# First graph convolution of a GNN kernel: transposed key order, one carry matmul a tile, deeper one-hot rings, and moved steps

## The chip, the cores and the metric

The kernel runs on one core of a Trainium2 chip. The metric is device time in microseconds (us); lower is better.

## The reference

The inputs are 6250 nodes with 128 features, 106250 edges sorted by destination, and 128 features per edge. Two graph convolutions with symmetric degree normalisation are followed by a message-passing layer; only the first convolution is touched by the change.

```python
def _gcn_conv(x, W, b, src, dst, n_nodes):
    h = x @ W
    norm = dinv[s] * dinv[d]                # dinv = rsqrt(degree)
    msgs = h[s] * norm[:, None]
    out = jax.ops.segment_sum(msgs, d, num_segments=n_nodes)
    return out + b
...
h = jnp.maximum(_layernorm(x, axis=-1), 0.0)
x = x + _L0_gnn_ref(h, ...)                 # two convolutions, relu between
h = jnp.maximum(_layernorm(x, axis=-1), 0.0)
x = x + _L1_gnn_ref(h, ...)                 # messages relu([x[src], e] @ W_msg + b), mean, update, layernorm
```

## The kernel before

The edges are cut into 104 supertiles of 1024 edges, each of 8 tiles of 128. The supertiles form 13 periods of 8. In each period five supertiles (40 tiles, t = 0 to 39) are handled **densely** and three are **gathered**.

- *Gathered*: GpSimd fetches the rows of the node table by indirect DMA, eight to a supertile (L616); TensorE sums them with one-hot matmuls (`aggregate`, L1173), and VectorE adds the sum to `acc` at a base that it holds in a register (`add_gather`).
- *Dense*: an edge's source is split into `src % 128` and `src // 128` (50 values, `HB`). Destinations of sorted edges are close together, so a tile's lie in a window of 12 (`WT`). For a tile T, VectorE makes three one-hots (`tile`): `lo_oh` (128), `key_oh` (600 = 50 x 12, the pair of `src // 128` and place in the window) and `carry_oh` (50: edges of the tile that belong to the next tile's first node). TensorE (`build`) multiplies them into a count matrix 128 x 600 in PSUM, in two halves of 300 columns, each in a bank of its own, since a bank holds 512. There are two such windows, `windows[T % 2]`. ScalarE copies the window as bf16 into a strip, 128 x 50 x 320, at an offset that it loads into a register (L836, L848). The strip of a whole period is applied in the next period: 49 blocks x 3 parts = 147 matmuls of 320 columns (`apply`, L1156), spread over the tiles from `FROM` = 3 on by `reach`. VectorE adds the result to `acc` (`add_dense`). Each strip is also stored to DRAM for the second convolution (SyncE), at the end of its period.

The key of an edge is `src_hi * 12 + place` (L1473), so a window's columns have `src_hi` outside and the place inside, and the carry's columns, place 0, lie 12 apart in both halves: two matmuls of 25 columns.

The rings: `key_oh` and `carry_oh` have KR = 4 buffers, `lo_oh` LR = 5. VectorE waits before tile T until tile T - 4 is built. The engines run their streams in the order in which they are written; semaphores join them. Between the tiles stand other steps at fixed tile numbers: one-hots for the gathered supertiles at 8, 16 and 24; `add_gather` at 1, 20 and 32; `add_dense` and `load_bases` at 2, each with a register load (L1643, L1633); the zero fill of the strip's last 44 columns at 10 (L1667), for which ScalarE waits at tile 20. From the fourth period on a chunk of four blocks of the second layer is worked in between (n = q - 3): `second_z`, `second_relu`, `second_mm`, `second_part0`, `second_rest`, `second_part1`, `second_part2`, `second_own`, one after the other across VectorE, ScalarE and TensorE.

The second convolution reads the strips back and applies them again, with its gathers beside; the message loop follows.

## Time and profile before

| | |
|---|---|
| median of 3 runs | 2385.19 us (2381.02 to 2386.4) |
| profiled execution | 2386.69 us |
| its span | 2384.8 us |
| TensorE busy | 1749.3 us (73%), mean granted clock 0.824 |
| TensorE weight load busy | 1448.2 us (61%) |
| VectorE busy | 1132.2 us (47%) |
| ScalarE busy | 834.4 us (35%) |
| GpSimd busy | 1396.0 us (59%) |

A busy share is a mean over stages that have different limits: in the profile's 40 slices GpSimd is at 5 tenths and less in slices 6 to 15 and at 7 for most of slices 16 to 40. So a stage is read by itself, by what its engines wait for. PE is TensorE, PEld its weight load, DVE VectorE, ACT ScalarE, POOL GpSimd; a q behind it is the engine's queue.

### The profile page before, as it was taken

What the parts mean: (1) busy time and instruction counts of PE and PEld (TensorE: products, weight loads), DVE (VectorE), ACT (ScalarE), POOL (GpSimd) and SP (SyncE); (2) the same over time, 40 slices, a digit from 0 to 9 for tenths busy, and PEclk for the clock granted to TensorE, in tenths of its full rate; (3) what the DMA queues carried; (4) which work ended last, traced back from release to release, by engine and by line L of the source; (5) the groups of instructions that cost most, each with busy time, mean ns of one, the idle gap of its engine ahead of it and who ended that gap; (6) DMA issues with size and microseconds to landing.
All of it is one profiled execution on the core that took longest, in us unless ns stands there. A gap on an engine that the chain in (4) does not pass through costs nothing.

```text
span 2384.8 us, 42825 instructions
## 1 busy us (share of the span) xinstructions
PE 1749.3 (73%) x13649; PEld 1448.2 (61%) x13649; DVE 1132.2 (47%) x4217; ACT 834.4 (35%) x1724; POOL 1396.0 (59%) x1477
## 2 busy tenths in 40 slices
PE   2995888888888847888887476666766576667674
PEld 2994556565556635666665466665666576557664
DVE  3846766776777611333333233443343434433443
ACT  1647666666666610111110122222222222222222
POOL 0001754445535207777774677777777777777775
PEclk9986898999899978899998687777777777777776
DMA  3003454334534384777773853343433344333441
GB/s 80 1 0 103 147 181 149 131 131 149 189 124 136 112 304 157 243 261 261 260 262 103 244 151 106 110 110 101 115 110 106 105 109 114 109 102 106 110 110 46
DMA packets 237230, 330.71 MB, mean 139 GB/s; under 512 B 27842, under 2 KB 202417, under 8 KB 233697
## 3 DMA queue, kind: packets, MB, share of 16 engines
q1 hardware_dynamic: 172260, 208.45, 26.1%
q0 software_dynamic: 56576, 115.96, 17.9%
q10 hardware_dynamic: 8188, 3.92, 0.7%
q8 instruction: 84, 1.38, 0.2%
q14 instruction: 122, 0.99, 0.1%
HBM read 249.28 MB, written 78.95 MB: 138 GB/s over the span
## 4 chain that ended last, share of the span: by engine, by line
POOL 34%; PE 28%; issue 18%; DMA 6%; DVE 6%; ACT 4%; DVEq 2%; ACTq 0%; SPq 0%; POOLq 0%
POOL gbuf L645 26%; PE banks L1156 11%; POOL gbuf L616 8%; PE banks L1145 5%; DMA gbuf<-table,idx_ring 4%; PE banks L989 3%; ACT arena L848 2%; PE banks L1173 2%; DMA arena<-in_src 1%; DVEq L1633 1%; PE banks L1288 1%; PE banks L1149 1%; PE banks L1013 1%; PE banks L1308 1%; DVE unit L1543 0%
## 5 line engine op out<-in xcount | busy, mean ns | idle before, releaser
L616 POOL DMA_INDIRECT gbuf<-table,idx_ring x624 | 599.9, 961 | 678.2 <-ACT idx_ring L823 406.9
L645 POOL DMA_INDIRECT gbuf<-table,idx_ring x832 | 790.6, 950 | 293.1 <-issue 246.9
L1156 PE MATMUL banks<-arena 128*128 128x320 bf16 x3822 | 637.7, 310 | 7.5 <-issue 5.1
L848 ACT ACTIVATE arena<-banks 128x600 f32 x520 | 376.5, 724 | 209.0 <-PE banks L1149 139.8
L1156 PEld LDWEIGHTS banks<-arena 128*128 128x128 bf16 x3822 | 348.7, 100 | 131.4 <-issue 7.8
L1288 PE MATMUL banks<-oh,gbuf 128*128 128x75 f32 x1664 | 264.0, 316 | 219.9 <-ACT gbuf L939 219.3
L1288 PEld LDWEIGHTS banks<-oh,gbuf 128*128 128x128 f32 x1664 | 247.9, 231 | 230.9 <-issue 230.9
L1308 PE MATMUL banks<-w_edge,arena 128*128 128x128 f32 x1664 | 287.3, 343 | 103.7 <-ACT arena L929 103.4
L1795 DVE TENSOR_TENSOR gbuf<-banks,gbuf 128x512 f32<-128x512 f32 x208 | 141.4, 690 | 446.2 <-DMA gbuf<-table,idx_ring 411.3
L1308 PEld LDWEIGHTS banks<-w_edge,arena 128*128 128x128 f32 x1664 | 266.5, 252 | 131.9 <-issue 94.4
L1145 PE MATMUL banks<-key_oh,lo_oh 128*128 128x300 bf16 x1040 | 238.1, 316 | 94.6 <-DVE carry_oh L1619 74.6
L939 ACT ACTIVATE gbuf<-gbuf 128x512 f32<-128x512 f32 x208 | 128.8, 629 | 357.4 <-DVE gbuf L1795 357.4
L929 ACT ACTIVATE arena<-banks 128x512 f32<-128x512 f32 x208 | 118.5, 596 | 321.9 <-PE banks L1298 277.8
L1616 DVE TENSOR_SCALAR key_oh<-iota_key,hi_key 128x600 bf16<-128x600 f16 x520 | 196.9, 379 | 0.0
L1759 DVE TENSOR_SCALAR oh<-iota_w,rel_col 128x75 f32<-128x75 f32 x832 | 174.8, 283 | 36.7 <-issue 36.2
L1145 PEld LDWEIGHTS banks<-key_oh,lo_oh 128*128 128x128 bf16 x1040 | 87.7, 102 | 163.7 <-DVE carry_oh L1619 108.7
L1615 DVE TENSOR_SCALAR lo_oh<-iota_key,lo_key 128x128 bf16<-128x128 f16 x520 | 138.9, 267 | 92.7 <-PE banks L1149 47.5
L1298 PE MATMUL banks<-ident,arena 128*128 128x128 f32 x832 | 159.4, 357 | 22.8 <-DMA arena<-in_edge_attr 20.5
L1298 PEld LDWEIGHTS banks<-ident,arena 128*128 128x128 f32 x832 | 140.8, 197 | 23.9 <-DMA arena<-in_edge_attr 13.4
L1149 PEld LDWEIGHTS banks<-carry_oh,lo_oh 128*128 128x128 bf16 x1014 | 107.3, 106 | 42.8
L1629 DVE TENSOR_SCALAR oh<-iota_w,rel_col 128x75 bf16<-128x75 f32 x624 | 130.1, 281 | 2.5 <-ACT acc L794 0.9
L1619 DVE TENSOR_SCALAR carry_oh<-iota_carry,carry_key 128x50 bf16<-128x50 f16 x507 | 127.6, 252 | 0.0
(193 smaller groups left out, 1425.3 us busy)
## 6 DMA issues: line engine op xcount, KB each, us to landing
arena<-in_edge_attr SPq DMA_DIRECT2D x104, 512.0 KB
strips_dram<-arena SPq DMA_DIRECT2D x13, 4000.0 KB
arena<-strips_dram SPq DMA_DIRECT2D x13, 4000.0 KB, 14.1
gbuf<-table,idx_ring POOLq DMA_INDIRECT x1456, 2.6
table<-arena SPq DMA_DIRECT2D x12, 384.0 KB, 4.5
table<-split_buf SPq DMA_DIRECT2D x12, 384.0 KB, 2.7
arena<-table SPq DMA_DIRECT2D x12, 384.0 KB, 5.8
dinv_bc<-dinv_dram SPq DMA_DIRECT2D x12, 256.0 KB, 8.1
```

Of the source, the lines that this page charges most:

```text
L616: pool.indirect_dma_start(out=G_split[:, u, j, :], out_offset=None, in_=split_tables[ph], in_offset=bass.IndirectOffsetOnAxis(ap=idx_ring[ ...
L645: pool.indirect_dma_start(out=G[:, u, j, :], out_offset=None, in_=msg_table, in_offset=bass.IndirectOffsetOnAxis(ap=idx_ring[:, u, j:j + 1 ...
L848: act.activation(strips[q % 2][:, :, bass.ds(off, WT)].rearrange("p (a h) w -> p a h w", a=2), windows[T % 2].rearrange("p a (h w) -> p a ...
L1145: last = pe.matmul(win[:, a, :], lo_oh[:, T % LR, :], key_oh[:, T % KR, a * HH * WT:(a + 1) * HH * WT], start=True, stop=t == 0)
L1156: last = pe.matmul(bank[:, 0:WS], splits[:, h, part, :], strip[:, h, :], start=h == 0 and part == 0, stop=h == HI - 1 and part == PARTS - 1)
L1288: last = pe.matmul(banks[6 + u % 2][:, 0:W], G[:, u, j, :], oh[:, u % 2, j, :], start=j == 0, stop=j == TILES - 1)
L1298: last = pe.transpose(banks[half][:, k * P:(k + 1) * P], edges[:, u, 4 * half + k, :], ident[:, :])
L1308: last = pe.matmul(banks[2 + 2 * (u % 2) + half][:, k * P:(k + 1) * P], edgeT[:, half, k * P:(k + 1) * P], w_edge[:, :], start=True, stop= ...
L1615: dve.tensor_scalar(lo_oh[:, T % LR, :], iota_key[:, 0:P], lo_key[:, q, r, j:j + 1], None, ALU.is_equal)
L1616: last = dve.tensor_scalar(key_oh[:, T % KR, :], iota_key[:, :], hi_key[:, q, r, j:j + 1], None, ALU.is_equal)
L1759: last = dve.tensor_scalar(row, iota_w[:, :, 0:W // WR], rel, None, ALU.is_equal)
L1795: dve.tensor_tensor(rows, q3(banks[2 + 2 * (u % 2) + half]), rows, ALU.add).then_inc(s_msum, 1)
```

## The change

1. The key becomes `place * 50 + src_hi`: a window's columns have the place outside. The halves are places 0 to 5 and 6 to 11, the carry's 50 columns are the first 50 of half 0, and one matmul of 50 columns stands between the two key matmuls. ScalarE's copy reads the window with a step of 50 and writes the same strip addresses.
2. KR 4 to 6, LR 5 to 8.
3. The bases of a period, eight registers in two sets, are loaded at tile 22 of the period before; `add_dense` takes its base from a register.
4. `add_gather` moves from tile 1 to 4, `add_dense` from 2 to 5, `FROM` from 3 to 5.
5. The zero fill goes from VectorE to GpSimd, behind the gathers of the period's second supertile.
6. The steps of the second layer move to later tiles.
7. In the second convolution the bases are loaded at a period's end for the next.

```diff
-    HH = HB // 2
+    WH = WT // 2
+    NH = HB * WH
-        KR, LR = 4, 5
+        KR, LR = 6, 8
-        windows = [pairs[n][:, :, 0:HH * WT] for n in range(2)]
+        windows = [pairs[n][:, :, 0:NH] for n in range(2)]
...
+                        if ph == 0 and u == 1:
+                            q = m // GS
+                            if q == 0:
+                                pool.wait_ge(s_relcol, 1)
+                            if q >= 2:
+                                pool.wait_ge(s_applied, q - 1)
+                                pool.wait_ge(s_strip_st[q % 2], 16 * (q // 2))
+                            pool.memset(strips[q % 2][:, :, TAIL_COL:WS], 0.0).then_inc(s_tail, 1)
...
-                        act.activation(strips[q % 2][:, :, bass.ds(off, WT)].rearrange("p (a h) w -> p a h w", a=2),
-                                       windows[T % 2].rearrange("p a (h w) -> p a h w", w=WT), ACT.Copy).then_inc(s_moved, 1)
+                        act.activation(strips[q % 2][:, :, bass.ds(off, WT)].rearrange("p h (a w) -> p h a w", a=2),
+                                       windows[T % 2].rearrange("p a (w h) -> p h a w", h=HB), ACT.Copy).then_inc(s_moved, 1)
...
                     for a in range(2):
-                        last = pe.matmul(win[:, a, :], lo_oh[:, T % LR, :], key_oh[:, T % KR, a * HH * WT:(a + 1) * HH * WT],
-                                         start=True, stop=t == 0)
-                    if t:
-                        for a in range(2):
-                            last = pe.matmul(win[:, a, :].rearrange("p (h w) -> p h w", w=WT)[:, :, 0], lo_oh[:, (T - 1) % LR, :],
-                                             carry_oh[:, T % KR, a * HH:(a + 1) * HH], start=False, stop=True)
+                        last = pe.matmul(win[:, a, :], lo_oh[:, T % LR, :], key_oh[:, T % KR, a * NH:(a + 1) * NH],
+                                         start=True, stop=t == 0 or a == 1)
+                        if t and a == 0:
+                            last = pe.matmul(win[:, 0, 0:HB], lo_oh[:, (T - 1) % LR, :], carry_oh[:, T % KR, :],
+                                             start=False, stop=True)
...
-                FROM = 3
+                FROM = 5
...
-            dve.scalar_tensor_tensor(key_f, srchi_f, float(WT), rel_f, ALU.mult, ALU.add).then_inc(s_keyrow, 1)
+            dve.scalar_tensor_tensor(key_f, rel_f, float(HB), srchi_f, ALU.mult, ALU.add).then_inc(s_keyrow, 1)
...
-                def load_bases(q):
-                    dve.load(bases, base_row[0:1, PER * q + DS:PER * q + PER])
+                def load_bases(k):
+                    dve.load(bases[k % 2], base_row[0:1, PER * (k % NPER):PER * (k % NPER) + PER])
+                    dve.reg_mov(dense_base[k % 4], bases[k % 2][0])
...
-                    base = dve.value_load(base_row[0:1, PER * (k % NPER):PER * (k % NPER) + 1], min_val=0, max_val=N - 1)
+                    base = dve.snap(dense_base[k % 4], min_val=0, max_val=N - 1)
```

The tile numbers of the steps, before and after:

| step | engine | before | after |
|---|---|---|---|
| add_gather of the last period | VectorE | 1 | 4 |
| add_dense | VectorE | 2 | 5 |
| load_bases | VectorE | 2 | 22 |
| second_z, second_rest, second_part2 | VectorE | 3, 12, 18 | 6, 19, 27 |
| second_relu, part0, part1, own | ScalarE | 5, 11, 15, 28 | 7, 13, 19, 34 |
| second_mm, second_own | TensorE | 8, 24 | 10, 31 |
| first apply | TensorE | 3 | 5 |

VectorE before, in the fourth period at tiles 1 to 3 (TENSOR_LOAD is a register load; the TENSOR_TENSOR rows are the adds of a gathered and of the dense sum):

```order
L1638 TENSOR_TENSOR acc<-acc,banks 128x75
L1615 TENSOR_SCALAR lo_oh<-iota_key,lo_key 128x128
L1616 TENSOR_SCALAR key_oh<-iota_key,hi_key 128x600
L1619 TENSOR_SCALAR carry_oh<-iota_carry,carry_key 128x50
L1643 TENSOR_LOAD base_row
L1643 ISA x2
L1645 ISA
L1645 TENSOR_TENSOR acc<-acc,banks 128x320
L1633 TENSOR_LOAD base_row
L1615 TENSOR_SCALAR lo_oh<-iota_key,lo_key 128x128
```

VectorE after, at tiles 4 to 6 of such a period:

```order
L1650 TENSOR_TENSOR acc<-acc,banks 128x75
L1625 TENSOR_SCALAR lo_oh<-iota_key,lo_key 128x128
L1626 TENSOR_SCALAR key_oh<-iota_key,hi_key 128x600
L1629 TENSOR_SCALAR carry_oh<-iota_carry,carry_key 128x50
L1657 ISA
L1657 TENSOR_TENSOR acc<-acc,banks 128x320
L1625 TENSOR_SCALAR lo_oh<-iota_key,lo_key 128x128
```

Both register loads are gone from this place, and it stands three tiles later.

TensorE before, at the start of the second period: the gathered sum of tile 39 (L1173), tiles 0 to 3 (L1145 keys, L1149 carries) and the first apply matmuls (L1156):

```order
L1173 MATMUL banks<-oh,gbuf 128x75 x24
L1145 MATMUL banks<-key_oh,lo_oh 128x300 x4
L1149 MATMUL banks<-carry_oh,lo_oh 128x25 x2
L1145 MATMUL banks<-key_oh,lo_oh 128x300 x2
L1149 MATMUL banks<-carry_oh,lo_oh 128x25 x2
L1145 MATMUL banks<-key_oh,lo_oh 128x300 x2
L1149 MATMUL banks<-carry_oh,lo_oh 128x25 x2
L1156 MATMUL banks<-arena 128x320 x3
```

TensorE after, at the same place, tiles 0 to 5 (where two key matmuls stand together, the second of one tile and the first of the next meet):

```order
L1182 MATMUL banks<-oh,gbuf 128x75 x24
L1155 MATMUL banks<-key_oh,lo_oh 128x300 x3
L1158 MATMUL banks<-carry_oh,lo_oh 128x50
L1155 MATMUL banks<-key_oh,lo_oh 128x300 x2
L1158 MATMUL banks<-carry_oh,lo_oh 128x50
L1155 MATMUL banks<-key_oh,lo_oh 128x300 x2
L1158 MATMUL banks<-carry_oh,lo_oh 128x50
L1155 MATMUL banks<-key_oh,lo_oh 128x300 x2
L1158 MATMUL banks<-carry_oh,lo_oh 128x50
L1155 MATMUL banks<-key_oh,lo_oh 128x300 x2
L1158 MATMUL banks<-carry_oh,lo_oh 128x50
L1155 MATMUL banks<-key_oh,lo_oh 128x300
```

One carry matmul of 50 columns stands for two of 25, and the apply matmuls begin two tiles later.

GpSimd after, in the first periods (each 24 are the gathers of three supertiles; before there is no MEMSET between them):

```order
L617 DMA gbuf<-table,idx_ring 128x384 x16
L628 MEMSET arena 128x50x44
L617 DMA gbuf<-table,idx_ring 128x384 x24
L628 MEMSET arena 128x50x44
L617 DMA gbuf<-table,idx_ring 128x384 x24
```

The fill stands behind the gathers of the period's second supertile and ahead of the third's.

## Rows read from the trace of the kernel before

**Rows 1.** Stages: us, busy of PE, PEld, DVE, ACT, POOL, clock, DMA share, GB/s.
```profile
224.70:264.30 39.60, 30.25 (x228) 20.34 (x229) 31.01 (x141) 29.32 (x42) 30.05 (x31) 0.61 0.32 89
264.30:306.10 41.80, 38.04 (x381) 26.58 (x379) 32.41 (x147) 28.56 (x43) 31.08 (x32) 0.96 0.51 166
306.10:349.10 43.00, 38.01 (x381) 26.92 (x378) 32.33 (x147) 28.87 (x43) 23.02 (x25) 0.92 0.45 154
349.10:835.70 486.60, 411.09 (x3957) 287.65 (x3956) 346.08 (x1535) 315.71 (x501) 219.58 (x225) 0.92 0.42 144
835.70:893.30 57.60, 26.12 (x207) 19.16 (x203) 8.05 (x23) 7.67 (x20) 0.00 (x0) 0.76 0.85 310
```

**Rows 2.** POOL's groups behind 893.4 and 1284 us: busy, mean ns | idle before.
```profile
L616 POOL DMA_INDIRECT gbuf<-table,idx_ring x312 | 296.2, 949 | 186.1 <-issue 93.2 <-DMA table<-split_buf 91.4 <-PE banks L1173 1.2
...
L645 POOL DMA_INDIRECT gbuf<-table,idx_ring x832 | 790.6, 950 | 293.1 <-issue 246.9 <-DMA kept_a<-pair 39.9 <-DVEq L1784 4.3
```

**Rows 3.** ACT's copies from PSUM: 349.1 to 835.7 us first, then before 255.
```profile
L848 ACT ACTIVATE arena<-banks 128x600 f32 x400 | 290.4, 726 | 171.9 <-PE banks L1149 119.9 <-ACT arena L848 39.0 <-PE banks L1145 8.7
...
L712 ACT ACTIVATE unit<-banks 128x512 f32<-128x512 f32 x13 | 7.7, 596 | 29.5 <-PE banks L1000 29.5
...
L667 ACT ACTIVATE src_col<-banks 128x416 int32<-128x416 f32 x2 | 0.9, 519 | 1.7 <-PE banks L977 1.7
```

**Rows 4.** Waits from 349.1 to 835.7 us: total us, times, longest us.
```profile
ACT arena L848 <- PE banks L1149: 119.9, 123, 4.3
...
PE banks L1145 <- DVE carry_oh L1619: 68.1, 24, 4.5
...
DVE unit L1543 <- ACT split_buf L783: 38.1, 10, 4.4
...
DVE lo_oh L1615 <- issue: 28.1, 10, 2.9
...
DVE acc L1645 <- issue: 7.5, 10, 1.0
```

**Rows 5.** PE in one period, start and length in us; then DVE's register load, ns.
```profile
550.57 0.68 PE L1145 MATMUL banks<-key_oh,lo_oh 128*128 128x300 bf16 x2 [4.23 <-DVE carry_oh L1619]
...
551.93 0.71 PE L1145 MATMUL banks<-key_oh,lo_oh 128*128 128x300 bf16 x2
...
564.26 0.43 PE L1145 MATMUL banks<-key_oh,lo_oh 128*128 128x300 bf16 x2 [2.36 <-DVE carry_oh L1619]
...
L1633 DVEq TENSOR_LOAD <-base_row x26: 753/1244/2827, 215.3 to 1265.4; - x26
```

**Rows 6.** From the chain that ended last, 800 to 812 us: start, us.
```profile
802.08 0.89 PE banks L1088 x8
802.97 0.26 PE banks L1145 x2
803.22 0.05 PE banks L1149 x2
803.27 0.82 PE banks L1156 x6
...
811.85 0.85 PE banks L1173 x24
```

**Rows 7.** ACT's copies, tiles 20 to 22 of the first period, and one later.
```profile
243.88 0.67 ACT L848 ACTIVATE arena<-banks 128x600 f32 x1 [0.19 <-ACT arena L848]
244.72 0.84 ACT L848 ACTIVATE arena<-banks 128x600 f32 x1 [0.17 <-ACT arena L848]
245.73 0.67 ACT L848 ACTIVATE arena<-banks 128x600 f32 x1 [0.17 <-ACT arena L848]
...
275.59 0.84 ACT L848 ACTIVATE arena<-banks 128x600 f32 x1 [1.74 <-issue]
```

**Rows 8.** POOL: the second supertile's last gather, and a fill before the loop.
```profile
244.04 0.96 POOL L616 DMA_INDIRECT gbuf<-table,idx_ring  x1 [0.30 <-issue]
...
L592 POOL MEMSET acc<- 128x960 bf16 x1 | 0.9, 892 | 0.0
```

45 lines of the change are left out of this document (21 added, 24 removed).

## The prediction, made before the changed kernel was run

> **What bounds the kernel now.** I read the stages first [rows 1]: five stretches cut at events of the scalar engine's copies. The first convolution runs from 224.7 to 835.7 us, a changeover follows until 893.3 us, and everything after that is the second convolution and the message loop. Then I asked what each stage waits for. Behind 893.3 us GpSimd issues 312 and then 832 indirect gathers [rows 2]: in the second convolution 296.2 us busy plus 93.2 us of issue gaps is 389 of its 391 us, that is 1.25 us a gather without a stop; in the message loop 832 x 1.25 = 1040 us. So no edit to TensorE, VectorE or ScalarE shortens what lies behind 893.3 us, save a little in the 40 us between the two loops. The change is decided in the first 669 us, and nearly all in the thirteen periods of 40 tiles.
>
> The ten periods with second-layer work take (835.7 - 349.1) / 10 = 48.7 us each [rows 1, 3]. No engine is full: TensorE 411 of 487 us, VectorE 346, ScalarE 316, GpSimd 220. Their waits [rows 4] are a ring: TensorE waits 68.1 us in 24 waits for VectorE's one-hots, ScalarE 119.9 us for TensorE, VectorE 38.1 us in 10 waits for ScalarE's `split_buf` and 28.1 us in 10 waits for "issue". The places are two per period [rows 5]. At tile 3 TensorE has stood 4.23 us: VectorE has first waited for the last gathered sum, then loaded two sets of bases into registers, of which one alone takes up to 2.83 us there, beside the store of the last strip. At tile 13 TensorE has stood 2.36 us: VectorE sat at `second_rest`, 3.8 us on average [rows 4], because ScalarE makes its input only after its own copy of tile 11. Four one-hot buffers cover neither. After each stop the clock is low: matmul groups start 1.36 us apart (550.57 to 551.93), where at the full clock a tile with three apply matmuls takes 0.26 + 0.05 + 0.41 = 0.72 us [rows 6].
>
> **The floor under these stops** is ScalarE's copy of a tile: 726 ns on average [rows 3] and 0.17 us before the next starts, so 0.90 us a tile; single ones start 0.84 or 1.01 us apart [rows 7]. TensorE's own work per tile is less: two 300-column matmuls 0.26, two carries 0.05, six apply matmuls 0.82, so 3.7 of them 0.50, together 0.81 us [rows 6].
>
> **Part by part.**
> 1. *Ring of 6, two loads out of tile 2, sums at tiles 4 and 5, `second_rest` at 19.* At the period's start VectorE still waits for the sum of tile 39, but it now waits with tiles 0 to 4 made and not 0 and 1. Behind it stand two adds and one tile, at most 0.87 us (all of VectorE's 346 us over 400 tiles), and no load. TensorE meanwhile has five tiles, which ScalarE's pace makes 4.5 us long. The 4.23 us stop should go. What is late next there is ScalarE's copy. At `second_rest` VectorE now comes when tile 13 is built, and ScalarE makes its input right behind its copy of tile 13: a wait of about 2 us with up to six tiles in hand, 5 us. The 2.36 us stop should go too. The eight-register load at tile 22 falls behind the store of the strip; the same load takes 0.75 us at least and 1.24 us at the median of the run [rows 5], and the ring covers it, as at tile 2 it does not.
> 2. *Carry.* Two 25-column matmuls take 0.05 us, 0.025 us each; one of 50 columns costs at least the 50/300 of a 0.13 us matmul, 0.02 us, and at most what it replaces. I take 0.025 us saved a tile, 1.0 us a period, but only where TensorE and not ScalarE is late, a third of the tiles: 0.3 us. The Trainium skill ("PSUM — Partial Sum Buffer", Specifications) says that a non-contiguous access pattern slows matmuls significantly. By that rule the strided carries would be dear and the change worth more; the row of 0.05 us for two shows no such cost.
> 3. *FROM 3 to 5.* The same 147 apply matmuls over 35 tiles instead of 37. Tiles 0 to 4 cost ScalarE's 0.90 each, the others stay near it: 0.26 + 0.03 + 4.2 x 0.137 = 0.86 us.
> 4. *The copy's new read order.* It reads PSUM with a step of 50 elements and writes the same strip addresses. Nothing in this trace reads just so. The nearest rows are copies that step over 128 elements (L667) [rows 3]: 416 elements in 519 ns against 596 ns for 512 contiguous ones. The 96 elements between them make 77 ns, 0.80 ns each, as much as any element costs, so the step is free. The other bound: the copy becomes longer; see the rivals on the copy. The durations of today's copies go with the strip offset that the inputs give: 0.67 to 0.70 us, but 0.81 to 0.85 where the offset modulo 8 is 5 or 7 (both in [rows 7]). The write order decides this, and it stays.
> 5. *The zero fill of the strip's tail on GpSimd.* It leaves VectorE's stream of tiles, which is no limit. On GpSimd 960 elements took 892 ns [rows 8], so 2200 take 2.0 us. GpSimd needs 24 x 1.25 + 2 = 32 us of a period of over 40, so its gathers stay in time. Only in the first period is it late: the gathers of the second supertile end at 245.0 us, so the fill ends near 247.4, and ScalarE, which waits for it at tile 20, is there at 243.9 [rows 7, 8]. That costs 3.5 us once. The Trainium skill ("SBUF — State Buffer", Who interferes with whom) says that a GpSimd operation and a VectorE operation in a two-port mode lock each other out. By that rule VectorE would also stand up to 2 us a period; the ring covers that, so the sum would be the same.
>
> **The new period.** Forty copies at 0.894: 35.8. Three gathered sums of 0.85 on TensorE [rows 6], of which 0.05 is hidden by the second window: 2.4. The second layer's eight matmuls, 0.89, and its own sums on TensorE, about as much, less the slack of the second window: 1.2. ScalarE's other work is (315.7 - 290.4) / 10 = 2.5 us [rows 1, 3], of which the 0.17 us gaps that it fills go off: 1.7. Tiles with six apply matmuls, 1.12 against 0.90, in part caught up: 0.3. Low clock behind the thin tiles 0 to 4: 1.0 (between 0 and 3 tiles x 0.5 = 1.5; in the first period, which has no apply work, the granted clock is 0.61 [rows 1]). Carry: -0.3. Sum 42.1 us, against 48.7: 6.6 x 10 = 66 us. The periods from 264.3 and 306.1 have no second-layer work: 39.2 instead of 43.0, and 40.9 instead of 41.8, where ScalarE's stand of 1.74 us at its own load of offsets [rows 7] stays: 4.7 us. First period: -3.5. Changeover: the dense add on which the last apply waits loses its own load, up to 1.0 us [rows 4]; the same in the 39.9 us between the two gather loops [rows 2], about 1 us. Total 66 + 4.7 - 3.5 + 2 = 69 us. The profiled execution took 2386.7 us (2384.8 span and 1.9 around it), 1.5 over the median of 2385.2. Prediction **2317 us**.
>
> **Rivals.**
> - *ScalarE at its floor* (chance 0.14). The sums hide behind the copies and the clock stays up: 35.8 + 1.7 + 1.9 = 39.4 us a period. 9.3 x 10 + 8 = 101 us less: 2286. For it: TensorE's work per tile is below ScalarE's. Against: a gathered sum holds TensorE 0.85 us at once [rows 6], and only two windows stand between the engines.
> - *The stops come back smaller* (0.12). VectorE's waits for the sums of tiles 15, 27 and 39 and for `second_rest` follow so closely that the ring is never full, and TensorE stands 2 us once a period and then runs slow for 1.4 us: 45.5 us, 32 + 2 us less, 2353. For it: VectorE has 34.6 us of work in 42. Against: five tiles at ScalarE's pace, 4.5 us, are longer than the longest of those waits now, 4.4 us [rows 4].
> - *The copy pays for its runs of six* (0.08). The output is now written as two runs of six elements per row. If each run is handled by itself, all copies could take the 0.84 us of today's long ones: 0.116 x 520 = 60 us back, 2377. The Trainium skill ("SBUF — State Buffer", Door 1) gives 16-byte lines whose crossing costs; the long copies at offsets 5 and 7 agree, as the run of twelve then touches three lines, those at offset 6, three lines too, do not.
> - *Slower: the copy's strided read is dear* (0.06). Every element then comes from another place of PSUM. The gain of 69 us is 0.133 us a copy; above 0.86 us a copy the change loses. At twice the 0.8 ns per element the 600 elements cost 0.48 us more: 520 x 0.48 - 69 = +180 us, 2567. Against it stand the two rows of part 4.
> - *Nothing happens* (0.02): the stops have another cause, 2385.
>
> **Numbers.** Forecast 0.58 with 2295 to 2340 of its own. The range takes in the floor and the returned stops: 2283 to 2356; outside are the last three rivals, 0.16, and a little below. 0.2% of this kernel, 5 us, is about what a measurement can tell from no change. Faster 0.91, same 0.03, slower 0.06.
>
> **What will show it.** In the profile after, between 349 and some 770 us: periods of 42 us; VectorE's one-hots as TensorE's releaser for under 10 us in all instead of 68; ScalarE busy or in its own 0.17 us gaps for over 85% of a period; the copy still at 0.72 us on average; the granted clock over 0.95; one wait of ScalarE for GpSimd's fill near 244 us. Behind the changeover 312 and 832 gathers at 1.25 us as now. I am wrong if the copy's duration moved, if TensorE still stands at tiles 3 to 6, or if the second convolution's GpSimd row shows a new wait.

## The result and the profile after

| | before | after |
|---|---|---|
| median of 4 runs | 2383.11 us (2379.91 to 2386.4) | 2301.38 us (2298.64 to 2303.93) |
| ratio, 95% interval | | 0.9657 [0.9638, 0.9676] |
| profiled execution, its span | 2386.69, 2384.8 us | 2298.64, 2296.6 us |
| VectorE busy, mean granted clock | 1132.2 us, 0.824 | 1143.3 us, 0.841 |

The change takes 82 us off; forecast were 68, as 2317 us. The stages first, cut at the same events as [rows 1]; the columns are the same (us, busy and count of PE, PEld, DVE, ACT, POOL, then the granted clock, the DMA share, GB/s):

```profile
225.30:268.00 42.70, 29.56 (x190) 15.81 (x191) 34.30 (x144) 29.33 (x42) 32.76 (x34) 0.57 0.30 84
268.00:306.70 38.70, 36.02 (x341) 24.90 (x339) 32.56 (x146) 28.55 (x43) 30.00 (x31) 0.99 0.51 169
306.70:345.40 38.70, 35.86 (x341) 24.67 (x338) 33.42 (x147) 28.90 (x43) 26.37 (x27) 1.00 0.51 179
345.40:756.30 410.90, 375.82 (x3570) 266.15 (x3568) 349.60 (x1515) 315.35 (x501) 238.57 (x236) 0.99 0.50 171
756.30:812.20 55.90, 26.08 (x206) 19.15 (x202) 8.14 (x23) 7.59 (x19) 0.00 (x1) 0.75 0.87 320
```

The ten periods with second-layer work went from 48.7 to 41.1 us each, the two ahead of them from 41.8 and 43.0 to 38.7, the first from 39.6 up to 42.7, the changeover from 57.6 to 55.9. ScalarE's busy time hardly moved (315.7 and 315.4 us in the ten periods): what went is waiting. VectorE's busy time rises by 11 us although the fill has left it (before, 13 fills of 0.98 us): in the run with the fill back on VectorE it is 1129.9 us, for the reason shown there. The waits of those ten periods, to be read beside [rows 4] (total us, times, longest us):

```profile
ACT arena L857 <- ACT arena L857: 46.0, 257, 0.6
ACT arena L857 <- PE banks L1155: 45.9, 82, 1.1
PEld banks L1155 <- issue: 40.7, 83, 0.9
PEld banks L1155 <- DVE carry_oh L1629: 29.0, 54, 1.5
PE banks L1155 <- ACT arena L857: 28.4, 59, 1.2
DVE acc L1650 <- PE banks L1182: 27.4, 17, 2.1
DVE lo_oh L1625 <- PE banks L1155: 20.7, 45, 0.7
PE banks L1155 <- DVE carry_oh L1629: 5.3, 14, 0.7
```

TensorE waited 68.1 us for VectorE's one-hots before and 5.3 now; ScalarE waited 119.9 us for TensorE and waits 45.9. TensorE now waits for ScalarE (28.4 us). ScalarE is busy (315.4 us) or in its own short gaps between copies (46.0 us) for 88% of these periods. ScalarE's copies themselves are what they were, 727 ns against 726 in [rows 3]:

```profile
L857 ACT ACTIVATE arena<-banks 128x600 f32 x400 | 290.8, 727 | 96.5 <-ACT arena L857 46.0 <-PE banks L1155 45.9 <-issue 1.8
```

**Two new stands** show in the copies. The first is the forecast one, at tile 20 of the first period, first ScalarE, then GpSimd:

```profile
243.61 0.67 ACT L857 ACTIVATE arena<-banks 128x600 f32 x1 [0.17 <-ACT arena L857]
247.69 0.67 ACT L857 ACTIVATE arena<-banks 128x600 f32 x1 [3.41 <-POOL arena L628]
```
```profile
245.63 1.95 POOL L628 MEMSET arena<- 128x2200 bf16 x1
```

The second was not in my sum. It is in every later period, between the copies of tiles 7 and 8; this is one of the ten periods. Behind it is the row of the register load (L845) at 515.7 us, its duration in ns (minimum, median, maximum), and that of all its 49 loads of the ten periods:

```profile
515.64 0.67 ACT L857 ACTIVATE arena<-banks 128x600 f32 x1 [0.19 <-PE banks L1155]
516.21 0.71 ACT L782 ACTIVATE unit<-unit,b_col 128x512 f32<-128x512 f32 x1
517.85 0.68 ACT L857 ACTIVATE arena<-banks 128x600 f32 x1 [0.93 <-issue]
```
```profile
L845 ACTq TENSOR_LOAD <-offset_row x1: 1920/1920/1920, 515.7 to 515.7; - x1
...
L845 ACTq TENSOR_LOAD <-offset_row x49: 538/547/1982, 352.0 to 747.6; - x49
```

ScalarE loads eight strip offsets into registers ahead of tiles 0, 8, 16, 24 and 32. The strip's store is issued at a period's start, here by SyncE at 508.42 us, and takes 13.1 us at the median (last column of the list of DMAs):

```profile
508.42 0.32 SPq L521 DMA_DIRECT2D strips_dram<-arena  x1
```
```profile
strips_dram<-arena SPq DMA_DIRECT2D x13, 4000.0 KB, 13.1
```

At tile 8 it is still under way, and the load takes 1.92 us instead of 0.55. Before, the 49 loads of the same kind in these periods took 550 ns at most: TensorE's stop at tile 3 had carried the load of tile 8 to 13.1 us behind the store's issue (361.2 and 348.1 us in the fourth period). After, it begins 7 us behind it (515.7 and 508.4 us).

### The profile page after: what moved, and what is told of

Read it like the earlier page. It is cut to its first block, busy times and chain, and to the rows that moved or that the text cites. A ratio compares the mean times of both kernels' runs of the same rounds, so it can differ in the third digit from the quotient of the medians.

```text
span 2296.6 us, 41796 instructions
## 1 busy us (share of the span) xinstructions
PE 1689.6 (74%) x13142; PEld 1398.9 (61%) x13142; DVE 1143.3 (50%) x4204; ACT 833.8 (36%) x1724; POOL 1419.0 (62%) x1490
## 4 chain that ended last, share of the span: by engine, by line
POOL 40%; PE 21%; issue 20%; DMA 7%; ACT 6%; DVE 3%; SPq 2%; ACTq 1%; POOLq 0%; DVEq 0%
POOL gbuf L654 30%; POOL gbuf L617 10%; PE banks L1165 8%; ACT arena L857 4%; DMA gbuf<-table,idx_ring 4%; PE banks L1155 4%; PE banks L998 4%; DMA arena<-in_src 2%; PE banks L1182 1%; SPq L567 1%; PE banks L1022 1%; DMA arena<-in_edge_attr 1%; DVE acc L1380 0%; PE banks L1009 0%; PE banks L1087 0%
## 5 line engine op out<-in xcount | busy, mean ns | idle before, releaser
L1165 PE MATMUL banks<-arena 128*128 128x320 bf16 x3822 | 614.9, 304 | 6.6 <-issue 5.4
L1165 PEld LDWEIGHTS banks<-arena 128*128 128x128 bf16 x3822 | 375.8, 99 | 140.3 <-issue 7.0
L1297 PE MATMUL banks<-oh,gbuf 128*128 128x75 f32 x1664 | 254.9, 308 | 231.5 <-ACT gbuf L948 230.7
L1317 PE MATMUL banks<-w_edge,arena 128*128 128x128 f32 x1664 | 277.4, 334 | 107.7 <-ACT arena L938 107.4
L1317 PEld LDWEIGHTS banks<-w_edge,arena 128*128 128x128 f32 x1664 | 256.6, 244 | 135.6 <-issue 98.6
L1626 DVE TENSOR_SCALAR key_oh<-iota_key,hi_key 128x600 bf16<-128x600 f16 x520 | 220.9, 425 | 0.0
L1155 PEld LDWEIGHTS banks<-key_oh,lo_oh 128*128 128x128 bf16 x1040 | 102.7, 100 | 137.1 <-DVE carry_oh L1629 54.8
L1625 DVE TENSOR_SCALAR lo_oh<-iota_key,lo_key 128x128 bf16<-128x128 f16 x520 | 166.3, 320 | 37.9 <-PE banks L1155 32.2
L1629 DVE TENSOR_SCALAR carry_oh<-iota_carry,carry_key 128x50 bf16<-128x50 f16 x507 | 137.9, 272 | 0.0
L1650 DVE TENSOR_TENSOR acc<-acc,banks 128x75 f32 x78 | 18.0, 231 | 213.3 <-PE banks L1182 198.9
## 6 DMA issues: line engine op xcount, KB each, us to landing
strips_dram<-arena SPq DMA_DIRECT2D x13, 4000.0 KB, 13.1
```

What stands on the lines that cost most here:

```text
L1155: last = pe.matmul(win[:, a, :], lo_oh[:, T % LR, :], key_oh[:, T % KR, a * NH:(a + 1) * NH], start=True, stop=t == 0 or a == 1)
L1165: last = pe.matmul(bank[:, 0:WS], splits[:, h, part, :], strip[:, h, :], start=h == 0 and part == 0, stop=h == HI - 1 and part == PARTS - 1)
L1297: last = pe.matmul(banks[6 + u % 2][:, 0:W], G[:, u, j, :], oh[:, u % 2, j, :], start=j == 0, stop=j == TILES - 1)
L1317: last = pe.matmul(banks[2 + 2 * (u % 2) + half][:, k * P:(k + 1) * P], edgeT[:, half, k * P:(k + 1) * P], w_edge[:, :], start=True, stop= ...
L1625: dve.tensor_scalar(lo_oh[:, T % LR, :], iota_key[:, 0:P], lo_key[:, q, r, j:j + 1], None, ALU.is_equal)
L1626: last = dve.tensor_scalar(key_oh[:, T % KR, :], iota_key[:, :], hi_key[:, q, r, j:j + 1], None, ALU.is_equal)
```

## One view for all runs: the spacing of the copies, tile by tile

From the starts of the 520 copies of a run I worked out the mean spacing behind each tile number over the nine periods from the fourth to the twelfth. A tile at ScalarE's pace shows 0.87 to 0.97. Columns: behind tile 2, tiles 3 to 6 together, tiles 7, 12, 15, 27, 39; then the mean period, the first period, and the us saved by the ratio of medians (1 - ratio) x 2383. The last two columns count, of the nine periods of the one profiled execution, those in which TensorE's granted clock was at 0.50 for some time among tiles 2 to 7, and among tiles 12 to 16. A difference of a few tenths of a us between two rows is first to be read beside these counts.

```
run               t2    t3-6   t7    t12   t15   t27   t39   period  first   saved  low2-7 low12-16
before            4.64  5.42  0.94  2.62  2.29  1.68  1.66   48.87   39.68     -       9        6
a1 rings          4.61  5.16  0.95  2.68  2.36  1.68  1.66   48.88   39.71     3       9        8
a2 order          4.56  5.35  0.99  2.61  1.72  1.61  1.63   47.85   39.49    12       9        3
a3 loads          0.96  4.10  2.23  2.64  2.12  1.69  1.66   44.44   39.28    51       0        6
d2 rings, places  0.96  4.82  2.46  2.55  1.71  1.68  1.71   45.12   39.69    43       8        2
d1 old steps      0.96  4.07  2.28  2.60  1.53  1.61  1.66   44.27   43.05    50       4        5
d3 old order      0.96  3.97  2.33  0.94  0.89  1.67  1.71   41.81   42.92    77       4        0
a4 old rings      0.96  4.21  2.26  0.91  0.88  1.61  1.66   41.64   42.64    75       5        0
after             0.96  3.75  2.27  0.91  0.87  1.61  1.65   41.14   42.70    82       2        0
b1 fill           0.96  3.96  2.28  0.91  0.88  1.61  1.66   41.33   39.46    84       6        0
b2 offsets        0.96  4.14  1.29  0.91  0.87  1.61  1.66   40.79   42.49    86       7        0
b3 both           0.96  3.99  1.28  0.91  0.88  1.59  1.66   40.45   39.59    93       5        0
c1 sums           0.96  3.72  1.24  0.91  0.88  0.89  0.87   38.90   38.51   110       0        0
c2 pieces         0.96  3.81  1.24  1.16  1.47  0.88  0.87   39.20   38.44   112       1        0
```

## Experiments: one part alone on the kernel before

**Rings alone.**

```diff
-        KR, LR = 4, 5
+        KR, LR = 6, 8
```

> The kernel before with only the two rings deepened (key and carry one-hots 4 to 6, low one-hots 5 to 8). My theory: each of the two stops of a period (TensorE 4.23 us at tile 3, 2.36 us at tile 13) is shortened by the two more tiles in hand, at most 2 x 0.9 = 1.8 us each, the low clock behind them stays: about 3 us a period, 12 periods, 2345 us, between 2335 and 2360. Rival (what holds VectorE, loads and sum, is the whole cause and depth is nothing): within 10 us of the kernel before.

Measured 2379.9 us, ratio 0.9988 [0.9977, 0.9998]. My theory fell: neither stop moved (4.64 to 4.61, 2.62 to 2.68). VectorE at the start of a period of this run:

```profile
495.86 0.23 DVE L1638 TENSOR_TENSOR acc<-acc,banks 128x75 f32 x1 [4.93 <-issue]
...
496.36 0.39 DVE L1616 TENSOR_SCALAR key_oh<-iota_key,hi_key 128x600 bf16<-128x600 f16 x1
...
497.87 0.49 DVE L1645 TENSOR_TENSOR acc<-acc,banks 128x320 f32 x1 [0.98 <-issue]
501.29 0.25 DVE L1615 TENSOR_SCALAR lo_oh<-iota_key,lo_key 128x128 bf16<-128x128 f16 x1 [2.93 <-issue]
```
```profile
L1633 DVEq TENSOR_LOAD <-base_row x1: 2841/2841/2841, 498.4 to 498.4; - x1
...
L1643 DVEq TENSOR_LOAD <-base_row x1: 1034/1034/1034, 496.4 to 496.4; - x1
```

The sum of tile 39 stands behind VectorE's tile 1. While VectorE waits for it, two tiles of the new period are made, and two remain two at any depth. (The view calls this 4.93 us "issue"; the sum's 24 matmuls began at 494.71 us and the next tile's at 495.56, so it is the wait for the sum.) Then come one tile, a load of 1.03 us and one of 2.84. The place of the wait in VectorE's order sets the tiles in hand; the ring only caps them.

**Order alone**: the transposed key, one carry matmul between the key matmuls, and the copy's new read, as in the diff of the change.

```diff
...
-            dve.scalar_tensor_tensor(key_f, srchi_f, float(WT), rel_f, ALU.mult, ALU.add).then_inc(s_keyrow, 1)
+            dve.scalar_tensor_tensor(key_f, rel_f, float(HB), srchi_f, ALU.mult, ALU.add).then_inc(s_keyrow, 1)
```

> The kernel before with only the transposed key, the one carry matmul and the copy's new read order. My theory: carry term 0.3 us a period, copy unchanged at 0.72 us: 4 us less than before at most, 2380, within 2372 to 2386; the stops stay. Rival, by the rule on non-contiguous access patterns: the two strided carries held TensorE longer than their rows of 0.05 us say, and this alone brings over 13 us.

Measured 2370.33 us, 0.995 [0.9933, 0.9966], 12 us: three times my theory, just short of the rival's 13. The copy is 725 ns. The gain is 1.0 us a period, 0.57 of it behind tile 15; the rest is up to 0.12 us at each of tiles 2, 4, 8, 14, 24 and 27. Against the rival of dear strided carries stands the start-to-start time of a tile with three apply matmuls at the full clock, 0.69 us after (503.68 to 504.37) against 0.72 before [rows 6]: 0.03 us. It is so over many tiles: those with six apply matmuls that TensorE makes without standing take 1.121 us before and 1.092 here (medians of 80 each). Two carries of 0.05 us together, against 50 columns at the rate of a 300-column matmul, 0.02 us, explain that without any dear stride.

Tile 15 gains more than that, and there it is the clock. In six of the nine periods before, the granted clock was at 0.50, the level of 1.2 GHz, for a part of tiles 13 to 15, right behind TensorE's stop; with the new order that is so in three. The three tiles take 4.56 to 5.06 us in such a period and 3.33 to 3.55 in the others. In the fourth period, tiles 13 to 15, before and in this run (columns as in the stages):

```profile
369.60:374.60 5.00, 5.00 (x50) 3.62 (x48) 5.00 (x24) 2.71 (x4) 0.00 (x0) 0.66 0.00 0
```
```profile
369.90:373.30 3.40, 3.40 (x48) 2.63 (x46) 3.40 (x19) 2.77 (x5) 0.00 (x0) 1.00 0.00 0
```

The run with rings and places below has the old order and shows the same 1.71 us at tile 15, with two such periods. So about half of the order's gain here came by the clock. Why the clock fell in three periods fewer is not shown.

**Loads alone**: bases in two sets of eight registers, loaded at tile 22 of the period before; the dense add's base from a register; sums still behind tiles 1 and 2, rings 4 and 5.

```diff
-                            if q < NPER:
-                                load_bases(q)
...
+                            if t == 22:
+                                load_bases(q + 1)
```

> The kernel before with only the register loads of the bases moved (eight registers in two sets, loaded at tile 22 of the period before, the dense add's base from a register); sums, rings and steps at their old tiles. My theory: of the 4.23 us stop at tile 3 the loads are the larger part, 0.75 to 2.83 us each: 2.5 to 3.4 us less in each of 12 periods, 30 to 40 us, 2347 (2340 to 2360). Rival: the wait for the sum of tile 39 alone keeps the stop, and the load only lay beside it: under 10 us.

Measured 2331.43 us, 0.9785 [0.9766, 0.9804]: 51 us, 5 in 8 of the whole gain and more than I gave them. The 3.7 us at tile 2 are the loads. Tiles 3 to 6 also give 1.3 us: behind the stop the clock had been at 0.50 in every period (columns low2-7), and in this run it is in none. And 1.3 us come back at once at tile 7 (0.94 to 2.23): the new stand of ScalarE is the price of an earlier tile 8, whose load now begins 7 to 8 us behind the store's issue and takes 1.86 to 1.99 us.

**Rings and places, loads kept**: rings 6 and 8, sums at tiles 4 and 5, `FROM = 5`, both loads kept, one directly before and one behind the dense add, now at tile 5. In this kernel `second_z` stays at tile 3, ahead of the dense add, so the second layer reads a chunk whose sum lacks that last part; the work is the same in kind and number.

```diff
-        KR, LR = 4, 5
+        KR, LR = 6, 8
...
-                FROM = 3
+                FROM = 5
...
-                        if t == 1 and q >= 1:
+                        if t == 4 and q >= 1:
                             add_gather(GS * q - 1)
-                        if t == 2:
+                        if t == 5:
```

> The kernel before with rings of 6 and 8, the sums at tiles 4 and 5 and FROM 5, but both register loads kept, directly behind the dense add at tile 5, and the old key order. Rings alone gained 2.5 us. Theory A (before, VectorE waited at tiles 1 and 2, so that only two or three tiles could ever be in hand whatever the depth): with the waits three tiles later the loads of up to 2.8 us are mostly covered, the stand at tile 3 (spacing 4.6 us) shrinks to 1 or 2 us somewhere in tiles 4 to 8, 25 to 45 us less than before, 2338 to 2358. Theory B (the loads must leave the store's time to gain anything): under 10 us.

Measured 2342.42 us, 0.982 [0.9796, 0.9844]: 41.6 us under its neighbour of 2383.99, within theory A. The same loads, three tiles later, leave 0.7 us at tile 5, 0.4 at tile 6 and the stand at tile 7; part of this is the clock, low in eight of the nine periods. So there are two cures for the same stop, each nearly sufficient, and the loads' cure is the better by some 8 us. Together they are not worth the sum: the run with the old steps below has both cures, the new order and the fill on GpSimd, and saves 50 us, no more than the loads alone.

## Experiments: one part undone in the kernel after

**Old rings.** 4 and 5 instead of 6 and 8.

```diff
-        KR, LR = 6, 8
+        KR, LR = 4, 5
```

> The kernel after with the rings put back to 4 and 5. My theory: with loads and steps moved no wait of VectorE is longer than some 2.5 us, which three to four tiles in hand nearly cover, so the rings are worth 5 to 15 us: 2306 to 2316. Rival: the rings are the change, and without them most of the gain is gone: above 2340.

Measured 2306.83 us, 0.9687 [0.9668, 0.9706]: the rings are worth some 5 to 7 us here, twice what they are alone, nearly all of it in tiles 3 to 6, where the clock was also low in five of nine periods against two.

**Old steps.** The unit steps at 5, 11, 15, 28 (ScalarE), 8, 24 (TensorE), 12, 18 (VectorE).

```diff
...
-                            if t == 19:
+                            if t == 12:
                                 second_rest(n)
...
```

> The kernel after with the second layer's unit steps at their old tiles on all three engines (ScalarE 5, 11, 15, 28; TensorE 8, 24; VectorE's rest and third part 12, 18). The parts measured so far leave 12 to 15 us of the 82 us for these steps. Theory A (where VectorE's wait for ScalarE's split_buf stands decides how many tiles it has made ahead): the spacing at tile 12 goes back to about 2.6 us and the one at tile 15 to 1.6 to 2.1, 1.2 to 1.5 us a period, 2313 to 2317. Theory B (rings of 6 cover the wait wherever it stands): within 4 us of the kernel after.

Measured 2331.3 us, 0.9789 [0.9765, 0.9814]: theory A in kind, but 30 us instead of 12 to 15. VectorE, then ScalarE, around tile 12:

```profile
491.80 1.13 DVE L1552 SCALAR_TENSOR_TENSOR unit<-banks,dinv,split_buf 128x128 f32<-128x128 f32 x4 [3.10 <-ACT split_buf L792]
```
```profile
490.64 1.13 ACT L792 ACTIVATE split_buf<-banks,dinv 128x128 bf16<-128x128 f32 x4
491.63 0.70 ACT L857 ACTIVATE arena<-banks 128x600 f32 x1
494.33 0.68 ACT L857 ACTIVATE arena<-banks 128x600 f32 x1 [2.00 <-PE banks L1155]
```

VectorE comes to `second_rest` with tile 12 made, and its input is made only behind ScalarE's copy of tile 11: one or two tiles in hand however deep the ring, the case of rings alone again. I had counted the 1.7 us at tile 12; another 0.7 lies at tile 11, where `part0`'s four operations now stand, 1.2 at tiles 14 and 15, 0.5 at tile 24, less what tiles 10, 13 and 31 to 34 give back. The part at tiles 14 and 15 is the clock again: tiles 13 to 15 take 4.63 to 4.99 us in the five periods in which it was low behind the stop, and 3.32 in the other four. The steps alone on the kernel before were not run.

**Old order.** The old key, two strided carries, the old read.

```diff
...
-            dve.scalar_tensor_tensor(key_f, rel_f, float(HB), srchi_f, ALU.mult, ALU.add).then_inc(s_keyrow, 1)
+            dve.scalar_tensor_tensor(key_f, srchi_f, float(WT), rel_f, ALU.mult, ALU.add).then_inc(s_keyrow, 1)
```

> The kernel after with the old key order, two strided carry matmuls behind the two key matmuls and the copy's old read. The new order alone brought 12 us on the kernel before, 1.0 us a period. Theory A (it shortens a tile on TensorE by about 0.03 us, which counts only where TensorE is late; after the change ScalarE mostly is): 2303 to 2308. Theory B (it counts in every tile at its full size): 12 us or more, above 2312.

Measured 2308.06 us, 0.9676 [0.9658, 0.9695]: 5 to 7 us, theory A with its upper end. On the kernel before it was 12, of which about half came by the clock at tiles 14 and 15; there is no stop at tile 13 here and no low clock behind it.

## Experiments: the new stands, and what is next

**Fill back on VectorE**, at its old tile 10; the rest as after. In the kernel after, the fill of the period whose offset load is shown above stood on GpSimd from 510.14 us, and VectorE's one-hots beside it:

```profile
509.46 2.69 DVE L1625 TENSOR_SCALAR lo_oh<-iota_key,lo_key 128x128 bf16<-128x128 f16 x1
509.63 2.67 DVE L1626 TENSOR_SCALAR key_oh<-iota_key,hi_key 128x600 bf16<-128x600 f16 x1
```
```profile
510.14 1.95 POOL L628 MEMSET arena<- 128x2200 bf16 x1
```

```diff
-                            pool.memset(strips[q % 2][:, :, TAIL_COL:WS], 0.0).then_inc(s_tail, 1)
...
+                            if t == 10:
...
+                                dve.memset(strips[q % 2][:, :, TAIL_COL:WS], 0.0).then_inc(s_tail, 1)
```

> The kernel after with the zero fill back on VectorE at tile 10. Known from the trace of after: each fill on GpSimd (1.95 us) holds one of VectorE's key one-hots for 1.85 to 2.72 us instead of 0.37. Theory A (the ring covers this stand, only the first period pays): the first period goes from 42.7 to 39.6 us, the others stay: 2298, within 2295 to 2301. Theory B (the stand eats the cushion that TensorE needs at tiles 7 to 9): 0.5 us less in each of the other 12 periods too, 2292 or less. In both no key one-hot above 0.6 us.

Measured 2300.38 us, 0.9649 [0.9629, 0.9669], not to be told from the kernel after (0.9657). The key one-hots of the ten periods, ns minimum, median, maximum, after and in this run:

```profile
L1626 DVE TENSOR_SCALAR key_oh<-iota_key,hi_key x395: 357/368/2722, 345.6 to 750.0; 128x600 bf16<-128x600 f16 x198
```
```profile
L1618 DVE TENSOR_SCALAR key_oh<-iota_key,hi_key x392: 359/369/566, 345.0 to 748.0; 128x600 bf16<-128x600 f16 x196
```

The long ones are gone with the fill on GpSimd (and VectorE's busy time falls by 13 us, though it makes the 13 fills itself again), and the first period is 3.2 us shorter, but the second is 0.7 longer and the mean of the nine 0.2. Both go with the clock: in the second period it was at 0.50 among tiles 3 to 7 here and not in the kernel after, and it was so among tiles 2 to 7 in six of the nine against two. Theory A has the first period right; theory B finds no support here.

**Offsets in three sets of registers**, none loaded beside a store.

```diff
-                        if t % TILES == 0:
-                            act.load(offsets, offset_row[0:1, q, t // TILES, :])
+                        if t in (14, 18, 26):
+                            load_offsets(q, {14: 2, 18: 3, 26: 4}[t])
+                        if t in (28, 34):
+                            load_offsets(q + 1, {28: 0, 34: 1}[t])
```

> The kernel after with ScalarE's strip offsets in three sets of eight registers, the first two rows of a period loaded at tiles 28 and 34 of the period before, the others at 14, 18 and 26, so that none is loaded beside the store of a strip. Theory A (the load at tile 8, up to 1.98 us beside the store, is what holds the copy of tile 8 back): the spacing of copies 7 and 8 falls from 2.27 to about 1.6 us, 0.7 us x 12, 2293 (2289 to 2297). Theory B (TensorE's tile 9 waits for VectorE anyway, 0.59 us): the stand moves to the next tile, under 3 us in all.

Measured 2297.48 us, 0.9638 [0.9619, 0.9657]. Tile 7 falls from 2.27 to 1.29, as theory A has it and more, and no load is long now (ns, the whole first convolution):

```profile
L840 ACTq TENSOR_LOAD <-offset_row x64: 539/547/560, 224.5 to 737.7; - x64
```

But tiles 3 to 6 take 0.4 us more and tile 10 another 0.2, so only 0.35 us a period stays. The part at tiles 3 to 6 is no moved stand, since these tiles come before the load. It goes with the clock, at 0.50 there in seven of the nine periods against two after: with it low, tiles 2 to 6 take 5.21 us here and 5.16 after, without 4.56 and 4.54. Whether the edit or chance brings the low clock is not shown; the mean granted clock of this kernel's four executions is 0.826 to 0.835, that of the kernel after 0.834 to 0.841. Theory B is left with the 0.2 us of tile 10.

**Both edits**, the two diffs above together.

> The kernel after with both edits (fill on VectorE, offsets in three sets). If the two causes are apart: the sum of both gains. If they cover each other at tiles 7 to 9: more than the sum, about 1.3 us a period off tile 7 and 3 us off the first period, 2282 (2279 to 2288).

Measured 2291.49 us, 0.9611 [0.959, 0.9632]: 10 us under after, less than the 19 I gave it. From the first to the last copy the profiled executions took 530.1 us after, 529.1 with the fill, 525.4 with the offsets and 518.5 with both: 11.6 off, where the two alone sum to 5.7. That speaks for two stands that cover each other; by the medians alone, with intervals of 5 us each way, it is not proven.

**Sums moved**, on top of both edits: that of tile 27 to tile 35, and that of tile 39 in four pieces behind tiles 0 to 3 of the next period; VectorE's adds of the two stand at tiles 1 and 9.

```diff
+                        if q >= 1 and t < 4:
+                            aggregate_late(GS * q - 1, t)
...
-                            if t == 27:
+                            if t == 35:
                                 aggregate(GS * q + 1)
-                            if t == 39:
-                                aggregate(GS * q + 2)
```

> The kernel with both edits and two of the three gathered sums of a period moved on TensorE: the one of tile 39 cut in four pieces behind tiles 0 to 3 of the next period, where TensorE has no apply work; the one of tile 27 to tile 35; VectorE's adds at tiles 9 and 1. Theory A (ScalarE is the bound, and a sum of 0.85 to 1.0 us at once is exposed because only two windows stand between the engines): spacings of 1.65 at tile 39 and 1.61 at tile 27 fall to 0.9 and some 1.1, 1.2 us x 13 = 16 us under the kernel with both edits. Theory B (TensorE's total is the bound): the time is late elsewhere, under 5 us.

Measured 2270.91 us, 0.9537 [0.9515, 0.9559]: 20.6 us under both edits, theory A. Tile 39 fell from 1.66 to 0.87, tile 27 from 1.59 to 0.89, tile 35 rose from 0.88 to 1.29. That is 1.1 us a period. Another 0.3 comes at tiles 3 to 6: with the pieces between the thin tiles the granted clock is never at 0.50 from the second period on, where it was in seven of twelve periods with both edits. A piece (L1187; start, us) lies between two tiles, and TensorE still waits for ScalarE before the next:

```profile
455.60 0.37 PE L1187 MATMUL banks<-oh,gbuf 128*128 128x75 bf16 x6
456.17 0.29 PE L1156 MATMUL banks<-key_oh,lo_oh 128*128 128x300 bf16 x1 [0.19 <-ACT arena L854]
...
456.45 0.37 PE L1187 MATMUL banks<-oh,gbuf 128*128 128x75 bf16 x6
```

TensorE is busy 369.74 of the 388.40 us of the ten periods (columns as in the stages), so little is left on it:

```profile
337.20:725.60 388.40, 369.74 (x3588) 267.56 (x3586) 341.29 (x1524) 314.58 (x501) 226.45 (x230) 1.00 0.53 183
```

This kernel is faster than both, by 4.6% than before and 1.3% than after.

**The second layer in pieces**, on top of that.

```diff
-                            if t == 10:
-                                second_mm(n)
-                            if t == 31:
-                                second_own(n)
+                            if 9 <= t < 13:
+                                second_mm(n, t - 9)
+                            if 30 <= t < 34:
+                                second_own(n, t - 30)
...
-                            if t == 13:
-                                second_part0(n)
+                            if 13 <= t < 17:
+                                second_part0(n, t - 13)
```

> The kernel with the sums moved, and the second layer's work cut into its four blocks, one per tile: its first matmuls at TensorE's tiles 9 to 12, ScalarE's first part at 13 to 16, the rest on VectorE at 21, ScalarE's second part at 22, VectorE's third at 28, the unit's own sums on TensorE at 30 to 33, ScalarE's copy at 35. Theory A (a step longer than the slack of two windows is exposed, pieces fill the 0.17 us gap that ScalarE has behind each copy): spacings at tiles 10, 13, 31 and 32 of 1.25, 1.59, 1.07 and 1.06 us fall, 0.8 to 1.2 us a period off, 2259 to 2263. Theory B (ScalarE and TensorE have no slack left): within 3 us of 2271.

Measured 2274.34 us, 0.9531 [0.9508, 0.9554], the same as before the cut: theory B. The spacings at tiles 10 and 13 fell from 1.25 and 1.59 to 0.89 both, but tiles 12, 15, 22 and 26 rose to 1.16, 1.47, 1.11 and 1.18, and tile 35 to 1.51. The work came out elsewhere.

## Why the prediction held, and where it did not

The time, 2301, is 16 us under the 2317 forecast and inside the forecast's own 2295 to 2340. By its steps:

- **What bounds the kernel: right.** The stops at tiles 3 and 13 are gone, the end of a tile is mostly set by ScalarE, and behind the changeover nothing of size moved.
- **Part 1: right as a whole, its credit wrong.** I argued from the ring ("four one-hot buffers cover neither"). At tile 3 four would have done once the loads were gone: loads alone took the spacing from 4.64 to 0.96, rings alone left it. I also took the row of the three-register load, 1.24 us at the median, for the eight-register load at tile 22; that takes 0.60 us. At tile 13 it is the place of `second_rest` and not the ring. What is said of the five tiles in hand is what run d2 shows. By size, the loads are 51 us alone (run a3) and the places of the second layer's steps 30 when undone (run d1); rings and order are 5 to 7 each when undone (runs a4 and d3).
- **The new period: 42.1 forecast, 41.1 measured**, by terms. In the kernel after, the 31 tiles beside which nothing else stands are spaced 0.91 us on average, 36.6 for forty. The forecast has 36.8 for the same: copies 35.8, six-apply tiles 0.3, low clock 1.0, carry -0.3. On top of it come the sums with 1.4 us (tiles 27 and 39; the one of tile 15 is hidden behind ScalarE's stand for `part0`), forecast 2.4; the second layer on TensorE 0.7 (tiles 10, 31, 32), forecast 1.2; ScalarE's other steps 1.1 (tiles 13, 19, 34), forecast 1.7. And the stand at tile 7, 1.4 us, was not in the sum. So the period came near the forecast partly by luck: three terms that were too large by 2.1 us together offset a stand that was missing.
- **The mis-sized term on the one side, low clock.** I had expected the thin tiles 0 to 4 to bring the clock down in every period. TensorE's rows by stretch (columns as in the stages), first the thin tiles of one period after, then those of another and the stretch behind them, last a stop before and the tiles behind it:

```profile
509.50:513.80 4.30, 2.26 (x16) 1.11 (x15) 4.26 (x8) 3.60 (x6) 3.82 (x4) 1.00 0.93 376
```
```profile
427.80:432.10 4.30, 1.90 (x15) 1.11 (x15) 4.26 (x8) 3.64 (x6) 3.53 (x4) 1.00 0.90 380
432.10:436.40 4.30, 4.29 (x23) 2.50 (x22) 4.30 (x23) 3.06 (x5) 3.39 (x4) 0.60 0.93 382
```
```profile
547.00:551.00 4.00, 0.43 (x2) 0.28 (x3) 1.21 (x5) 0.53 (x2) 2.60 (x3) 0.59 0.94 401
550.50:554.50 4.00, 3.93 (x21) 2.37 (x22) 4.00 (x19) 1.75 (x3) 3.09 (x4) 0.50 1.22 425
```

  Before, the clock was at 0.50, the level of 1.2 GHz, behind the stop at tile 3 in all twelve periods from the second on. After, it stayed at 1.00, the level of 2.4 GHz, in nine of them, and fell in three (from 432.5, 678.2 and 719.2 us), where TensorE had stood for 0.74 us at most and had only the thin tiles behind it. So the thin tiles can cost the clock too, as I had said, but they do so in fewer periods. What they cost is in the rows: tiles 2 to 6 took 5.16 us on average in the three periods and 4.54 in the nine, so 0.6 us three times, 0.15 us a period instead of 1.0. The profiled execution is the fastest of its four, with a mean granted clock of 0.841 against 0.834 to 0.838, so its three may be few: the run with the old rings has five of twelve, the one with the offsets moved nine. The first period, forty tiles without apply work, had a mean of 0.57. With the loads alone, where the apply work still starts at tile 3, it fell at the start of none of the twelve. So the later `FROM` may have this price, but no run moves it alone.
- **The missing term on the other side, tile 7.** 1.36 us a period, of which the load is 1.0 (run b2). I had the row: 275.59 us with 1.74 us of "issue" in the second period [rows 7]. I kept it there and did not ask why the ten periods showed none: their load of tile 8 began 13 us behind the store's issue, that of the second period 10 (273.0 and 263.0 us), and the change brings all twelve to 7 or 8. It is the case of my own question, what is late next when a stall goes.
- **The second and third periods**: 4.7 us forecast, 7.4 measured. The second also had its stop from the loads: with the loads alone it takes 38.73 us, like after. I had left it at 40.9.
- **Carry: 0.3 us a period forecast**, 0.5 here (run d3, 5 to 7 us in 13 periods), 1.0 on the kernel before (run a2). About half of that last is the clock at tiles 14 and 15. A tile gains 0.03 us and not 0.025, and a third of forty tiles makes 0.4. That TensorE is late in more tiles than that is not shown; of 400 copies after, 82 waited for it.
- **First period: right**, +3.1 us against +3.5: the wait is 3.41 us. **Changeover: not shown.** It is 1.7 us shorter, forecast up to 1.0. But counted from the last copy to the first gather it takes 58.5 us before, 56.8 after and 56.7 in run a1, which touches nothing there; over the fourteen traces it is between 56.1 and 59.0. The rest of the difference of the two profiled executions, 7 us, lies behind 812.2 us, 6.3 of it in the pause between GpSimd's two loops (39.9 and 33.6 us). It can't be put down to the change: over the fourteen profiled executions that pause is between 33.6 and 40.9 us, and it is 34.6 in run a2, which touches nothing there. Before's profiled execution is 3.6 us above its median, after's 2.7 below; that is the same 6.3.
- **Fill and the shared port.** The Trainium skill ("SBUF — State Buffer", Who interferes with whom) has GpSimd and VectorE lock each other out when VectorE runs in a two-port mode. The trace agrees: beside the 1.95 us fills, key one-hots of 1.85 to 2.72 us instead of 0.37 in every one of the ten periods; in which mode VectorE ran, no row shows. The forecast that the ring covers it held near enough: taking it away gave nothing measurable by itself.
- **Rivals.** The floor (39.4 us a period) was not reached by this change; with the offsets, the fill and the sums moved a period takes 38.9. The strided carry by the rule of the Trainium skill ("PSUM — Partial Sum Buffer", Specifications) would have made the order worth more. The trace does not agree: the start-to-start times give 0.03 us a tile. The copy's two runs of six and its strided read cost nothing: 727 ns. As in the kernel before, the long copies, 0.81 us and more, are those at strip offsets of 5 or 7 modulo 8.

Open stay: why the clock falls behind the thin tiles in some periods and not in others that look alike, and whether the fill and the offsets change how often.

## What to carry to other kernels

A deeper ring between two engines does nothing if the producer waits, in its own order, for something the consumer does late: count the tiles made ahead at the waiting instruction, not the buffers. When a stop goes, list every small read that it had kept out of a long transfer, since it now starts inside it. And cut a block of work on the second-busiest engine into pieces at tiles where that engine has slack, but only while it has some. Before you put a few tenths of a us down to an edit, count in how many periods of the two traces the granted clock was low.

## What the runs showed of the hardware

- A load of eight registers takes 0.55 us on ScalarE, but 1.8 to 2.0 where it begins 7 to 8 us behind the issue of a 4,000 KB store of 13.1 us (kernel after). On VectorE eight take 0.60 us in the kernel after, but three took 2.6 to 2.8 beside the store (kernel before). With all loads moved away from the store (run b2) none of 64 on ScalarE took over 0.56.
- Beside a 1.95 us fill on GpSimd one of VectorE's one-hots of 600 16-bit elements took 1.8 to 2.7 us instead of 0.37, in all thirteen periods (kernel after).
- Reading PSUM with a step of 50 elements costs ScalarE nothing: 727 ns and 726 for 600 elements.
- Two carry matmuls of 25 columns, written with a step of 12 elements, and one of 50 contiguous columns differ by 0.03 us a tile (1.121 and 1.092 us a tile with six apply matmuls, kernel before and run a2, medians of 80 tiles each).
- ScalarE's copy into the strip took 0.81 to 0.88 us at strip offsets of 5 or 7 modulo 8, and 0.66 to 0.71 at all others, 6 too (480 copies each, kernels before and after; the offsets worked out from the inputs).
- TensorE's granted clock stayed at 1.00 behind one stretch in which it was busy for 2.26 of 4.30 us, and fell to 0.50 behind another with 1.90 of 4.30 (kernel after). Tiles 2 to 6 took 4.54 us where it stayed and 5.16 where it fell.
